# First stage of an attention and feed-forward layer in batches of four row tiles, with the feed-forward rows prepared in the second stage

### What does this kernel compute?

```python
xn = _layernorm(x)                              # x: (4, 4096, 1024)
# attention, width 1024, on xn
q, k, v = xn @ Wq.T + bq, xn @ Wk.T + bk, xn @ Wv.T + bv
q, k = q*t + rotate_every_two(q)*t, k*t + rotate_every_two(k)*t
attn = softmax(q @ k.T / sqrt(512)) @ v
# feed-forward, 1024 -> 4096 -> 1024, on xn
h = layernorm(xn, gamma, beta)
h = gelu(qlinear(h, w1, b1))                    # rows rounded to 127 steps, weights to -1, 0, 1
ffn = qlinear(h, w2, b2)
return x + attn + ffn
```

### What does the change do?

The first stage goes by groups `g` of four row tiles: 8 key banks and, for own tiles, 8 query banks, over six PSUM banks in place of four. Scale and bias are made for four tiles at once, in slots that tables fix. Eight x tiles are held in place of four. Wk and Wq go straight into their bfloat16 tiles by DMAs on GpSimd's queue that cast; the 16 VectorE casts are gone. The feed-forward's second normalisation, gamma, beta, rounding and transposition leave the first stage: in step `i` of the second stage the row tile `i+2` is read again, ScalarE normalises it, GpSimd applies gamma and beta, VectorE takes the row maximum, ScalarE rounds, VectorE centres, and two DMA transposes write `tin`. The load of that tile from `xq_sp` is gone.

```diff
+TR_SLOTS = ((11, 12, 13, 14), (9, 11, 12, 14), (9, 11, 12, 14), (9, 11, 12, 14),
+            (1, 3, 4, 6), (1, 3, 4, 6), (1, 3, 4, 6), ())
+STAT_SLOTS = ((4, 5, 6, 7), (0, 1, 2, 3, 7, 9, 11), (0, 4, 6, 8, 10), (0, 2, 4, 6, 10, 12),
+              (0, 1, 4, 6), (0, 2), (), ())
+NORM_SLOTS = ((8,), (4,), (1, 11), (7,), (2,), (3,), (), ())
...
-                        e.dma_start(out=stage_k(pi), in_=d["wk_c"][pi]).then_inc(a_wk[pi], 16)
...
+                    e.wait_ge(a_x[2], 16)
+                    for pi in range(8):
+                        e.dma_start(out=wk[:, pi * 1024:(pi + 1) * 1024], in_=d["wk_c"][pi]).then_inc(a_wk[pi], 16)
+                    for pi in range(8):
+                        e.dma_start(out=wq[:, pi * 1024:(pi + 1) * 1024], in_=d["wq_c"][pi]).then_inc(a_wq[pi], 16)
...
-                    for n in range(32):
-                        product(n, 0, wk, a_wkc)
-                        if n + 4 < NT_K:
-                            xn_transposes(n + 4)
-                        product(n, 1, wk, a_wkc)
-                        if n < 16:
-                            product(n, 0, wq, a_wqc)
-                            product(n, 1, wq, a_wqc)
-                            xq_transposes(n)
+                    for g in range(8):
+                        for s in range(banks(g)):
+                            product(g, s)
+                            if s in TR_SLOTS[g]:
+                                xn_transposes(4 * g + 4 + TR_SLOTS[g].index(s))
...
+                            evict(g, s)
+                            t = stat_tile(g, s)
+                            if t is not None:
+                                row_stats(t)
+                            b = norm_batch(g, s)
+                            if b is not None:
+                                norm_rin(4 * b, 4)
+                            b = norm_batch(g, s - 1) if s else None
+                            if b is not None:
+                                norm_bias(4 * b, 4, b + 2)
...
+                        if 16 <= i + 2 < 32:
+                            t = i + 2
+                            e.wait_ge(p_f, 8 * i + 8)
+                            e.wait_ge(p_cx, t - 15)
+                            for h in range(2):
+                                e.dma_start_transpose(
+                                    out=tin[t % 2][:, h * 512:(h + 1) * 512].rearrange("p (s q) -> p s q", s=4),
+                                    in_=xqb[t % 2][:, h * 512:(h + 1) * 512]).then_inc(p_in[t % 2], 16)
...
+                    for f in range(16):
+                        e.wait_ge(p_ln, f + 1)
+                        e.tensor_tensor(out=l2[f % 2], in0=l2[f % 2], in1=gamma, op=ALU.mult).then_inc(p_gm, 1)
+                        e.wait_ge(p_gm, f + 1)
+                        e.tensor_tensor(out=l2[f % 2], in0=l2[f % 2], in1=beta, op=ALU.add).then_inc(p_bt, 1)
...
+                            if 16 <= i + 2 < 32:
+                                if c == (4 if i < 16 else 3):
+                                    row_scale(i + 2)
+                                if c == (5 if i < 16 else 4):
+                                    row_centre(i + 2)
...
+                    def row_norm(t):
+                        f = t - 16
+                        e.wait_ge(p_l2[f % 2], 16 * (f // 2 + 1))
+                        e.activation(out=l2[f % 2], in_=l2[f % 2], func=AF.Identity, scale=stc(RS2 + f),
+                                     bias=stc(NM2 + f)).then_inc(p_ln, 1)
...
+                            if i + 2 < 32:
+                                row_norm(i + 2)
...
+                                if c == 3 and i + 2 < 32:
+                                    row_round(i + 2)
```

More of the change, by code:

```diff
@@ L33 @@
 MV = 0
[L34 to L52, removed]
+RSD = 64
+NMR = 96
+RS2 = 128
+NM2 = 144
+RIN = 160
+W2A, W2B = 192, 208
+A127 = 224
+RQ = 240
+C0 = 256
+MAGP = 260
+EB = 262
+QM = 264
+LS = 265
+RL = 266
+TOT = 268
+MW = 270
+SW = 272
+HM, HA = 274, 275
+SX2 = 276
+SC2 = 278
+AMX = 280
+SX = 282
+TR_SLOTS = ((11, 12, 13, 14), (9, 11, 12, 14), (9, 11, 12, 14), (9, 11, 12, 14),
[3 more added lines that the diff above has]
+NORM_SLOTS = ((8,), (4,), (1, 11), (7,), (2,), (3,), (), ())
 ABS_STEP = (1, 1, 2, 2, 2, 2, 2, 1)
@@ L108, in build_nc @@
         with contextlib.ExitStack() as es_a:
-            x = [sb(es_a, f"x{i}", [128, H], F32) for i in range(4)]
+            x = [sb(es_a, f"x{i}", [128, H], F32) for i in range(8)]
             xnT = [sb(es_a, f"xnT{i}", [128, 4096], BF16) for i in range(2)]
@@ L146, in build_nc, with banks, bank0, stat_tile @@
             a_xn = sem("a_xn_made")
[L147 to L152, removed]
+            a_xnv = sem("a_xn_made_dve")
             a_trx = sem("a_xn_transposed")
-            a_trq = sem("a_xq_transposed")
             a_xnT = sem("a_xnT_evicted")
-            a_xqT = sem("a_xqT_evicted")
             a_mm = sem("a_bank_done")
             a_ev = sem("a_bank_evicted")
-            a_qsp = sem("a_q_spilled")
-            a_xsp = [sem(f"a_xq_spilled{i}") for i in range(2)]
+            a_qsp = [sem(f"a_q_spilled{i}") for i in range(4)]
+            a_f2 = sem("a_ffn_norm_step")
+            a_r2 = sem("a_ffn_norm_scale_made")
             a_tin = [sem(f"a_tile_loaded{i}") for i in range(2)]
-            def bank_no(n):
-                return 4 * n if n < 16 else 64 + 2 * (n - 16)
+            def banks(g):
+                return 16 if g < 4 else 8
+            def bank0(g):
+                return 16 * g if g < 4 else 64 + 8 * (g - 4)
+            def stat_tile(g, s):
+                return 4 + sum(len(v) for v in STAT_SLOTS[:g]) + STAT_SLOTS[g].index(s) if s in STAT_SLOTS[g] else None
+            def norm_batch(g, s):
+                return 1 + sum(len(v) for v in NORM_SLOTS[:g]) + NORM_SLOTS[g].index(s) if s in NORM_SLOTS[g] else None
+            def applied(t):
+                return (0, 1, 0, 1)[t] + 1 if t < 4 else t - 1
             with nc.Block("phaseA") as blk:
@@ L170, in load_x @@
                     def load_x(t):
[L171 to L180, removed]
@@ L216, in _, with load_tab @@
-                    e.wait_ge(a_xsp[0], 16 * 8)
-                    e.wait_ge(a_xsp[1], 16 * 8)
+                        if 8 <= t < 12 and t % 4 >= 2:
+                            e.wait_ge(a_xnv, t - 9)
+                        elif 8 <= t:
+                            e.wait_ge(a_xn, applied(t - 8))
+                        e.dma_start(out=x[t % 8][:], in_=d["x_keys"][t * 128:(t + 1) * 128, :]).then_inc(a_x[t % 8], 16)
+                    def load_tab(g, b):
+                        if g:
+                            e.wait_ge(a_ev, bank0(g) - 8 + 2 * b + 2)
+                        e.dma_start(out=tab[b][:], in_=d["rope_c"][4 * g + b]).then_inc(a_tab[b], 16)
@@ new lines, in _ @@
+                    load_x(0)
+                    load_x(1)
+                    e.dma_start(out=identb[:], in_=d["ident_b"]).then_inc(a_c, 16)
+                    load_x(2)
+                    load_x(3)
+                    e.dma_start(out=bk[:], in_=d["bk_c"]).then_inc(a_b, 16)
+                    e.dma_start(out=bq[:], in_=d["bq_c"]).then_inc(a_b, 16)
+                    load_tab(0, 0)
+                    e.wait_ge(a_wk[2], 16)
+                    load_tab(0, 1)
+                    e.wait_ge(a_wk[4], 16)
@@ new lines, in _ @@
+                    load_tab(0, 2)
+                    e.wait_ge(a_wk[6], 16)
+                    load_tab(0, 3)
+                    for t in range(4, 8):
+                        load_x(t)
+                    e.wait_ge(a_wq[5], 16)
+                    for t in range(8, 12):
+                        load_x(t)
+                    for g in range(7):
+                        if 1 <= g <= 2:
+                            for j in range(4):
+                                load_x(12 + 4 * g + j)
+                        for b in range(4):
+                            if g == 0:
+                                load_x(12 + b)
+                            load_tab(g + 1, b)
+                            if 2 <= g <= 3:
+                                load_x(16 + 4 * g + b)
@@ L234, in _, with product @@
                 @blk.tensor
                 def _(e):
[L236 to L243, removed]
+                    def product(g, s):
+                        k = bank0(g) + s
+                        pi, own = s % 8, s >= 8
+                        bank = PB[k % 6]
+                        if k >= 6:
+                            e.wait_ge(a_ev, k - 5)
@@ L287, in _, with evict @@
                 @blk.vector
                 def _(e):
-                    k = 0
                     nb = 0
-                    na = 0
-                    def evict(n, j, dst, bias):
-                        nonlocal k
-                        pi = 2 * (n % 4) + j
-                        if j == 0:
-                            e.wait_ge(a_tab[n % 4], 16 * (n // 4 + 1))
+                    nf = 0
```

(95 more changed lines are left out.)

323 lines of the change are left out of this document (111 added, 212 removed).

### Where does the old version spend its time?

How to read it: one execution, slowest core, us unless ns; L and a number is a source line. 1 busy time by engine, 2 the same in 40 slices (tenths; PEclk the granted TensorE clock), 3 DMA queues, 4 the chain that set the end, 5 groups by cost and what they waited for, 6 DMA issues and landing times.

```text
span 1281.9 us, 19038 instructions; the slowest of 8 cores (1268.7 to 1281.9 us)
## 1 busy us (share of the span) xinstructions
PE 1162.5 (91%) x5634; PEld 532.9 (42%) x5634; DVE 745.6 (58%) x1493; ACT 451.6 (35%) x755; POOL 200.7 (16%) x249
## 2 busy tenths in 40 slices
PE   0288999897999999999999999989999999999997
PEld 0134444342444444444444444434444444444443
DVE  2788886632345444777777772445555445555542
ACT  1445664412344433221222122323443333443332
POOL 1444520003012112222232220000000000000000
PEclk9979999998999999999999999989999999999999
DMA  8534555429599999999999977473333432333433
GB/s 283 178 99 124 151 179 171 148 75 255 99 271 285 270 240 287 231 237 218 239 242 237 239 187 242 102 182 83 79 85 89 107 80 74 83 86 87 91 91 83
DMA packets 202726, 211.07 MB, mean 165 GB/s; under 512 B 146816, under 2 KB 155008, under 8 KB 202624
## 3 DMA queue, kind: packets, MB, share of 16 engines
q1 hardware_dynamic: 179680, 129.10, 39.9%
q0 software_dynamic: 22944, 80.75, 22.7%
HBM read 142.68 MB, written 33.55 MB: 137 GB/s over the span
## 4 chain that ended last, share of the span: by engine, by line
PE 58%; DMA 8%; DVE 4%; issue 4%; ACT 2%; SPq 0%; DVEq 0%; POOL 0%; ACTq 0%; POOLq 0%
PE pb L634 28%; PE pb L618 27%; DMA stg<-w_c 4%; PE pb L655 3%; DMA w1q_sp<-stg 2%; DMA pt<-pr 2%; ACT pr L874 1%; DVE fb L697 1%; DVE stg L772 1%; DVE stg L767 1%; DMA xr<-b_bc 1%; ACT ob L884 0%; ACT stg L903 0%; SPq L545 0%; PE pb L646 0%
## 5 line engine op out<-in xcount | busy, mean ns | idle before, releaser
L634 PE MATMUL pb<-big,pt 128*128 128x512 bf16 (+1 forms) x2048 | 477.6, 382 | 12.7 <-DMA pt<-pr 12.7
L618 PE MATMUL pb<-big,tin 128*128 128x512 bf16 (+1 forms) x2048 | 481.3, 383 | 3.8 <-DVE fb L697 2.7
L634 PEld LDWEIGHTS pb<-big,pt 128*128 128x128 bf16 x2048 | 201.3, 98 | 258.1 <-issue 19.6
L618 PEld LDWEIGHTS pb<-big,tin 128*128 128x128 bf16 x2048 | 201.3, 99 | 246.8 <-issue 13.3
L720 DVE SCALAR_TENSOR_TENSOR fb<-pb,st,big 128x512 f32<-128x512 f32 x128 | 96.1, 751 | 193.1 <-PE pb L618 186.4
L874 ACT ACTIVATE pr<-fb,st 128x512 bf16<-128x512 f32 x128 | 90.6, 710 | 256.0 <-DVE st L705 255.8
L895 ACT ACTIVATE fb<-fb 128x512 f32<-128x512 f32 x128 | 80.3, 628 | 258.4 <-DVE fb L720 258.4
L697 DVE TENSOR_SCALAR_CACHE_REDUCE fb<-pb 128x512 f32<-128x512 f32 x128 | 87.6, 687 | 106.2 <-PE pb L618 95.8
L249 PE MATMUL pb<-xnT,wk 128*128 128x512 bf16 x512 | 122.3, 389 | 2.0 <-ACT xnT L398 2.0
L584 POOL DMA_DIRECT2D stg<-w_c x128 | 69.9, 547 | 306.1 <-DVE stg L772 135.5
L890 ACT ACTIVATE pr<-fb,st 128x512 f16<-128x512 f32 x128 | 93.5, 800 | 28.1 <-DVE st L742 28.1
(11 more groups left out here) (71 smaller groups left out, 763.2 us busy)
## 6 DMA issues: line engine op xcount, KB each, us to landing
stg<-w_c POOLq DMA_DIRECT2D x128, 512.0 KB, 6.2
x<-x_keys SPq DMA_DIRECT2D x32, 512.0 KB, 4.6
tab<-rope_c SPq DMA_DIRECT2D x32, 256.0 KB, 4.9
xr<-x_keys SPq DMA_DIRECT2D x16, 512.0 KB, 6.5
partial<-xr SPq DMA_DIRECT2D x16, 512.0 KB, 5.7
xr<-partial SPq DMA_DIRECT2D x16, 512.0 KB, 4.3
out<-xr SPq DMA_DIRECT2D x16, 512.0 KB, 3.1
big<-wk_c SPq DMA_DIRECT2D x8, 512.0 KB, 18.1
```

What stands on the lines that cost most here:

```text
L618: mm = e.matmul(FB[k % 4][:], tin[t % 2][:, j * 128:(j + 1) * 128], (big0[:, c * 4096 + j * 512:c * 4096 + (j + 1) * 512] if t < 16 else w ...
L634: mm = e.matmul(OB[h][:], pt[:, c * 512 + s * 128:c * 512 + (s + 1) * 128], (big1[:, c * 4096 + s * 1024 + h * 512:c * 4096 + s * 1024 + ( ...
```

### How long did it take before?

| | us |
|---|---|
| median of 3 runs (1291.30 to 1373.31) | 1306.54 |
| the profiled execution, its own time | 1283.51 |
| its span on the slowest core (1268.7 to 1281.9 on the eight) | 1281.9 |
| TensorE busy | 1162.5 (91%) |
| VectorE busy | 745.6 (58%) |
| ScalarE busy | 451.6 (35%) |
| GpSimd busy | 200.7 (16%) |

### Faster or slower?

Run time went down by 4.7%.

| | before | after |
|---|---|---|
| median of the runs, us | 1303.33 (4 runs, 1291.30 to 1373.31) | 1237.49 (4 runs, 1225.09 to 1238.71) |
| ratio after to before, 95% interval | | 0.953 [0.941, 0.965] |
| profiled execution, its own time, us | 1283.51 | 1238.23 |
| spans of the eight cores, us | 1268.7 to 1281.9 | 1220.5 to 1236.7 |

The kernel is faster. The ratio leaves out the execution of 1373.31 us, a slow one, and counts the profiled one of 1283.51. A variant's ratio is better held against these than against 0.953.

What follows compares the result with a forecast made beforehand. The first stage was taken as held by TensorE's waiting, not its limit. Minus 56 to 65 us there and plus 4 to 10 later take the span from 1282 to near 1226; timed runs somewhat above: 1238 us, 8 in 10 between 1208 and 1272.

Steps and rivals of the forecast that it cites:

- batches of four: First stage: four tiles at a time, scales made a group ahead, leave about 6 of TensorE's 42.2 us waits, minus 36.
- off the path: First stage: VectorE's 16 casts and half of ScalarE's work go, which does not count once batches run ahead; no size given.
- The start: Before the first transpose: of 31.9 us waiting for an identity queued behind the key weights, 12 us are given back.
- The transposes: First stage: the 128 transposes of the feed-forward rows leave TensorE, some 8 us as an estimate.
- The border: Between attention and feed-forward: w1's loads queue behind the first row's transposes, costing 4 us.
- Little in the steps: 16 second-stage steps: added ScalarE and VectorE passes cost little, as both wait for TensorE; with the border plus 4 to 10 us.

### Why was the prediction right in its time and wrong in its main step?

**The main cause.** The first stage became 63.5 us shorter (its end moved from 289.6 to 226.1 us), and the largest part of it that was measured is that GpSimd no longer multiplies and adds gamma and beta there, which had held VectorE up. With GpSimd's part alone left out of the kernel before, the stage ended at 260.9 us, 28.7 us earlier, some 3 of them from two loads that go with it. With all of the feed-forward rows' work moved to the second stage and nothing else changed it ended at 250.9, another 10.0 us earlier. Loading the identity first on top of that gave 4.6 us more (246.3). The last 20.2 us belong to what is left: the order by groups, transposes placed late in a group, eight x tiles, six banks, the order of the loads, and the feed-forward's scales made once for all own tiles in place of in each tile's chain. How they divide stays open; of the parts tried, the casting DMA gives nothing (225.4 us with VectorE casting again) and neither does making scales in fours (225.9 us with scales made tile by tile).

**The step that failed.** The prediction gave 36 us to the batches of four, "with their scales made a group ahead", because TensorE waited 42.2 us for normalised tiles and the chain between ScalarE and VectorE was made tile by tile. The wait was read rightly and it went (10.2 us are left besides the start, where 6 were forecast), but its cause was not the number of hand-offs: with the rows moved and the identity first, all that the batches and the order by groups still gave lies within the last 20.2 us, and with GpSimd's part alone left out, still tile by tile, the wait fell to 25.9 us. The chain was long because one VectorE product of 128x1 elements in it took 891 ns beside GpSimd's work and 160 ns without it; VectorE's casts of Wq took 2025 ns and not 690, and all of VectorE's work in the stage 201.0 us and not 171.2. GpSimd's own passes were not what was waited for: the VectorE maximum that comes after them stood idle 0.0 us for them in the kernel before. The prediction called the removed ScalarE and VectorE work off the path and put nothing on GpSimd; the moved rows turned out to be the larger gain. The trace of before had the sign: a one-column product with a mean of 891 ns, among one-column reciprocals of 164 ns.

The Trainium skill, "SBUF — State Buffer", section "Who interferes with whom", says that GpSimd and VectorE share a port pair, that a VectorE instruction with two inputs in SBUF or in a two-port mode contends for it, and that the loser blocks fully. The trace agrees in both kinds: the product of two columns (891 ns beside GpSimd, 160 without) and the cast (2025 and 690 ns).

**The start.** The prediction gave it 12 us of a 31.9 us wait for the identity. In the kernel before, with the identity loaded first and nothing else changed, the first product came 9.5 us earlier and the stage's end 9.4, so the term was near, but a little large: 17.4 us of the wait remained as one for the first normalised tile. In the whole change the first product moved by 33.1 us, from 52.8 to 19.7; with GpSimd's part left out it moved by 9.1, with all the rows' work moved by 10.4, and with the identity first on top of that by 23.4.

**The transposes.** The prediction took 8 us for the 128 transposes that leave TensorE. No run shows this alone; in the trace of before eight of them took 0.44 us of TensorE's time, 7 us for 16 tiles. With the 12 and the 36 us the terms make 56; the prediction does not say what the other 9 up to its 65 are.

**The border.** The prediction put 4 us between attention and feed-forward, because w1's loads come to stand behind the first row's transposes. The place and the order were right, and with the loads moved ahead again 3.9 us came back (50.2 to 46.3), but the border had cost 12.6 us (37.6 before). What was not seen is what else stands in that queue: the store of the partial result, behind eight loads of together 6 MB, landed 14.8 us after its issue, and the last attention tile's transposes wait for it; and with the loads ahead TensorE waited 6.5 us for the first row's transposes instead. With the first row's maximum and centring two places earlier on VectorE as well, the border was 39.4 us, so 10.8 of the 12.6 us are this order and these places together. The Trainium skill, "DMA: Bandwidth & Descriptors", section "Queues, rings and completion order", says that each DMA engine consumes the descriptors of a sequencer's row in ring order. The trace is in line with it: the store landed 14.8 us after its issue behind the loads, and some 6 us after it before the change; the runs do not tell this from a mere sharing of bandwidth.

**The steps.** "Little in the steps" held: the feed-forward steps took 429.1 us against 426.9. GpSimd now slows VectorE there (centring 598 ns on average in place of 287), but VectorE had been idle for half of this stage (busy 202 of 402 us), and TensorE waits 2.3 us for chunks, as before (2.2). The prediction said that ScalarE and VectorE wait for TensorE there; the rows that it named show them waiting for each other, and the room is seen in another row: VectorE's evictions of hidden chunks waited 149.2 us for TensorE before and 88.5 after.

**The time.** 1238 us was forecast and 1237.5 measured, and that is luck in part. The forecast was a span of 1226 us plus some 12 us by which the timed runs lie above it. The slowest span came out at 1236.7 us, and that execution's own time, 1238.23, lay 1.5 us above it: two misses of some 11 us cancelled. The first stage's 63.5 us lie within the 56 to 65 that the sum gave, by other terms; the span was missed because the second stage took back 15.6 us, not 4 to 10. Over the eight cores the median span fell by 48.6 us and the longest by 45.2, not by 56.

### What carries over to other kernels?

Before a wait between two engines is put down to the number of hand-offs, look for a tiny operation on the chain whose mean is several times that of its like: another engine may be holding up the one that runs it, and here taking that engine's work elsewhere gave more than any reordering that was tried alone. Work that is moved should go to a stage where the engine that it disturbs has time to spare; here leaving GpSimd's passes out of one stage gave 28.7 us, and with them the steps of the other grew by 2.2. When an instruction is put into an engine's queue, look at what stands behind it in that queue, not only at what it waits for.

### What did the runs show of the hardware?

GpSimd's passes also show in the new place. In the first feed-forward step after the change, on core 3, GpSimd ran (start us, us):

```profile
793.81 2.35 POOL L611 TENSOR_TENSOR stg<-stg 128x1024 f32<-128x1024 f32 x1 [13.32 <-ACT stg L950]
796.30 2.34 POOL L613 TENSOR_TENSOR stg<-stg 128x1024 f32<-128x1024 f32 x1
```

and VectorE beside it:

```profile
792.81 0.48 DVE L786 TENSOR_SCALAR pr<-pr 128x512 bf16<-128x512 f16 x2
793.80 0.75 DVE L758 SCALAR_TENSOR_TENSOR fb<-pb,st,big 128x512 f32<-128x512 f32 x1 [0.51 <-PE pb L631]
795.75 0.69 DVE L767 TENSOR_REDUCE mx<-fb 128x1 f32<-128x512 f32 x1 [1.20 <-ACT fb L936]
796.36 2.64 DVE L786 TENSOR_SCALAR pr<-pr 128x512 bf16<-128x512 f16 x2
```

Two centrings take 0.48 us before GpSimd starts and 2.64, to 799.00, beside its second pass, which ends at 798.64. The eviction from PSUM at 793.80 (0.75 us) and the maximum at 795.75 (0.69) run at their usual length. Over the whole kernel the centring's busy time rose to 73.2 us, where 128 at 287 ns make 36.7, and the feed-forward steps are 2.2 us longer.
